# A graph attention layer: maxima of runs on 128 partitions, one-hot comparison with a broadcast operand

### What is the reference?

```python
xn = layernorm(x)
feat = xn @ W_n                                    # 8 heads of 32
el, er = einsum(feat, attn_l), einsum(feat, attn_r)  # 4 types for each head
e = (sum_t(el[src] * mask) + sum_t(er[dst] * mask) + sum_t(em * mask)) / 3
e = where(e > 0, e, 0.2 * e)
e_max = segment_max(e, dst)                        # the maximum over each run of equal dst
a = exp(e - e_max[dst]); a = a / segment_sum(a, dst)[dst]
x = x + segment_sum(feat[src] * a, dst) + mix(xn)  # mix: linear attention over the nodes
x = x + ffn(layernorm(x))                          # eight experts of three layers each
```

### Which lines change?

The running maxima go from 16 partitions with 1024 elements to 128 partitions (2 visits, 8 heads, 8 chunks) with 128 elements. The two scans are then short; what crosses from chunk to chunk is taken by two 32-column transposes, two scans over 31 elements, a transpose back, and two operations that join the carried maxima to the tile. The logits are laid out by visit, head and chunk, so TensorE turns them with one transpose instead of eight, and the maxima back likewise. The penalties for this are tables of 448 entries for each chunk, made on VectorE later in the node phase and stored later. The one-hot selection is a comparison of two tensors, the second of them the node number broadcast along the row, instead of a comparison with a scalar for each partition. The sums have four PSUM banks instead of two. The last four steps of the loop are put in another order. In the node phase 27 groups are fetched ahead instead of 26, the right-hand attention terms are taken with the third product of the attention instead of with the table, and the table is stored two tiles at a time.

```diff
+JHC = 2 * H * C
+Q = 32
+TB = 3 * P + 2 * Q
+TP = P
+TR = 2 * C
+TN = TR * P
...
-PRE = 26
+PRE = 27
 EARLY = 18
...
-            def store_table(t, s):
-
-                pool.wait_ge(trow_ok, t * 2 + 1)
-                if t >= XB:
-                    pool.wait_ge(table_out[t % XB], 16 * (t // XB))
-                pool.dma_start(scr["table"][t], trow[:, t % XR, :]).then_inc(table_out[t % XB], 16)
-
-            tiles(pool, (store_table, 0), unrolled=True)
+            def store_table(n):
+
+                t, m = 2 * n, min(2, NT - 2 * n)
+                pool.wait_ge(trow_ok, t + m)
+                if n >= XB:
+                    pool.wait_ge(table_out[n % XB], 16 * (n // XB))
+                pool.dma_start(scr["table"][t:t + m].rearrange("a p c -> p a c"), trow[:, t % XR:t % XR + m, :]) \
+                    .then_inc(table_out[n % XB], 16)
+
+            for n in range(TPAIRS):
+                store_table(n)
...
                 act.mul(trow[:, t % XR, :], ps_row[t % 4][:, 0:ROW], rstd_x[:, t:t + 1]).then_inc(trow_ok, 1)
-                act.mul(er_f[:, t, :], ps_row[t % 4][:, ROW:ROW + HT], rstd_x[:, t:t + 1]).then_inc(trow_ok, 1)
...
+                act.mul(flat(er_f, t), ps_v[s][:, D:ROW], rstd_x[:, row_of(t)]).then_inc(kept, 1)
...
+            own = d_ext[:, 1:TN + 1].rearrange("p (r n) -> p r n", n=P)
+            NEXT, BACK, CUM, START, CUMB = 3 * P, 3 * P + Q, slice(0, P), slice(P, 2 * P), slice(2 * P, 3 * P)
+
             def short_dst():
-                dve.tensor_copy(d16[:, :], d_lin[:, :]).then_inc(derived, 1)
+                dve.tensor_copy(d16[:, :], d_ext[:, 1:TN + 1]).then_inc(derived, 1)
 
             def run_starts():
-                dve.tensor_tensor(starts[:, :], d_lin[:, :], dp_lin[:, :], ALU.not_equal).then_inc(step, 1)
+                dve.tensor_tensor(tabs[:, :, START], own, d_ext[:, 0:TN].rearrange("p (r n) -> p r n", n=P),
+                                  ALU.not_equal).then_inc(tabled, 1)
+
+            def apart_before():
+
+                dve.tensor_tensor(tabs[:, :, CUM], own, d_ext[:, 0:TN:P].unsqueeze(2).broadcast_to([TP, TR, P]),
+                                  ALU.not_equal).then_inc(tabled, 1)
+                dve.wait_ge(tabled, 2)
+                dve.memset(tabs[:, 0:TR:C, CUM], 1.0).then_inc(tabled, 1)
+
+            def apart_after():
+
+                dve.tensor_tensor(tabs[:, :, CUMB], own, d_ext[:, P + 1:TN + 2:P].unsqueeze(2).broadcast_to([TP, TR, P]),
+                                  ALU.not_equal).then_inc(tabled, 1)
+                dve.wait_ge(tabled, 4)
+                dve.memset(tabs[:, C - 1:TR:C, CUMB], 1.0).then_inc(tabled, 1)
+
+            def chunk_rows():
+
+                dve.wait_ge(tabled, 5)
+                for g in range(2):
+                    rows = slice(g * C, g * C + C)
+                    for to, of in ((NEXT, P - 1), (BACK, 2 * P)):
+                        dve.tensor_copy(tabs[:, rows, to:to + Q].rearrange("p c (a n) -> p c a n", n=C),
+                                        tabs[:, rows, of].unsqueeze(1).unsqueeze(1).broadcast_to([TP, C, Q // C, C])) \
+                            .then_inc(tabled, 1)
 
             def penalties():
-                dve.wait_ge(step, 8)
-                dve.tensor_scalar(pen[:, :], starts[:, :], NEG, None, ALU.mult).then_inc(derived, 1)
+                dve.wait_ge(tabled, 9)
+                dve.tensor_scalar(tabs[:, :, :], tabs[:, :, :], NEG, None, ALU.mult).then_inc(derived, 1)
...
-                  at={14: edge_tables, 16: short_dst, 18: run_starts, 20: penalties, 27: visit_rows, 36: partial(center_qk, 0),
+                  at={14: edge_tables, 16: short_dst, 27: visit_rows, 30: run_starts, 34: apart_before, 44: apart_after, 36: partial(center_qk, 0),
                       38: partial(center_qk, 1), 40: partial(center_v, 0), 42: partial(center_v, 1)}, start=center_weights)
+            chunk_rows()
+            penalties()
...
-                    last = pe.matmul(ps_v[s][:, 0:D], part(xq, t, k), wqkv[:, k, 2 * D:3 * D],
+                    last = pe.matmul(ps_v[s][:, 0:ROW], part(xq, t, k), wqkv[:, k, 2 * D:3 * D + HT],
...
-                sp.dma_start(penr[H * j:H * j + H, s, :], scr["pen"][row_of(g * GE, GE + 1)].rearrange("(a n) -> a n", a=1)
-                             .broadcast_to([H, GE + 1])).then_inc(in_[s], 16)
+                sp.dma_start(tabr[C * H * j:C * H * (j + 1), s, :],
+                             scr["tabs"][row_of(g), :, :].broadcast_to([H, C, TB])).then_inc(in_[s], 16)
...
-        ps_e = ps("ps_e", [P, 1024])
+        ps_e = ps("ps_e", [JHC, 4, P])
         ps_m = ps("ps_m", [P, 512])
         ps_p = ps_m[:, 4 * C * H:6 * C * H]
         ps_o = ps("ps_o", [P, C, P], BF16)
-        ps_s2 = ps("ps_s2", [P, 2, 512])
-        ps_s = [ps_s2[:, i, :] for i in range(2)]
+        ps_s4 = ps("ps_s4", [P, 4, 512])
+        ps_s = [ps_s4[:, i, :] for i in range(4)]
...
-                    act.mul(tmp[:, j, cols], ps_s[j][:, cols], sc[:, j, 1, h:h + 1]).then_inc(tmp_ok, 1)
+                    act.mul(tmp[:, j, cols], ps_s[2 * q + j][:, cols], sc[:, j, 1, h:h + 1]).then_inc(tmp_ok, 1)
...
-                    dve.tensor_scalar(ohT[:, q, j, :], d16r[:, s, j, :], nodeid[:, row_of(k * 2 + j)], None,
+                    dve.tensor_tensor(ohT[:, q, j, :], d16r[:, s, j, :],
+                                      nodeid[:, row_of(k * 2 + j)].broadcast_to([P, GE]),
                                       ALU.is_equal).then_inc(ohT_ok, 1)
...
+            BACK_SCANNED, ENDS_TURNED, CARRIES_SCANNED, CARRIES_TURNED, JOINED_BEFORE = 1, 3, 5, 6, 7
+
             def scans(k, s):
+                crossed = k * JOINED_BEFORE
                 dve.wait_ge(eT_ps, k + 1)
-                dve.tensor_tensor_scan(ps_e[0:2 * H, 0:GE], penr[:, s, 0:GE], ps_e[0:2 * H, 0:GE], NEG,
+                dve.tensor_tensor_scan(ps_e[:, 1, :], tabr[:, s, P:2 * P], ps_e[:, 0, :], NEG,
                                        ALU.add, ALU.max).then_inc(runf_ok, 1)
+                dve.wait_ge(runf_ok, k + 1)
+                dve.tensor_tensor_scan(ps_e[:, 2, ::-1], tabr[:, s, 2 * P:P:-1], ps_e[:, 1, ::-1], NEG,
+                                       ALU.add, ALU.max).then_inc(crossing, 1)
+                dve.wait_ge(crossing, crossed + BACK_SCANNED)
+                for i, at in enumerate((0, P - Q)):
+                    dve.transpose(edges_of[:, i * Q:i * Q + Q], ps_e[:, 2, at:at + Q]).then_inc(crossing, 1)
+                dve.wait_ge(crossing, crossed + ENDS_TURNED)
+                dve.tensor_tensor_scan(carry[:, 1:Q], tabr[:, s, 3 * P:3 * P + Q - 1], edges_of[:, Q:2 * Q - 1], NEG,
+                                       ALU.add, ALU.max).then_inc(crossing, 1)
+                dve.tensor_tensor_scan(carry[:, 2 * Q - 2:Q - 1:-1], tabr[:, s, TB - 1:TB - Q:-1], edges_of[:, Q - 1:0:-1],
+                                       NEG, ALU.add, ALU.max).then_inc(crossing, 1)
+                dve.wait_ge(crossing, crossed + CARRIES_SCANNED)
+                dve.transpose(carried[:, :], carry[:, :]).then_inc(crossing, 1)
+                dve.wait_ge(crossing, crossed + CARRIES_TURNED)
+                dve.scalar_tensor_tensor(ps_e[:, 3, :], tabr[:, s, 0:P], carried[:, Q - 1:Q], ps_e[:, 2, :],
+                                         ALU.add, ALU.max).then_inc(crossing, 1)
                 if not known(k, 1):
                     dve.wait_ge(m_ps, k)
-                dve.wait_ge(runf_ok, k + 1)
-                dve.tensor_tensor_scan(runm[:, ::-1], penr[:, s, GE:0:-1], ps_e[0:2 * H, GE - 1::-1], NEG,
-                                       ALU.add, ALU.max).then_inc(runm_ok, 1)
+                dve.wait_ge(crossing, crossed + JOINED_BEFORE)
+                dve.scalar_tensor_tensor(runm[:, :], tabr[:, s, 2 * P:3 * P], carried[:, Q:Q + 1], ps_e[:, 3, :],
+                                         ALU.add, ALU.max).then_inc(runm_ok, 1)
 
             def differences(k, s):
...
             def last_steps(k, s, q, w, q1):
 
 
-                if k == K - 1:
-                    join(k - 2, q, 0)
                 scans(k, s)
                 at = [slot_of(k, j) for j in range(2)]
                 dve.wait_ge(runm_ok, k + 1)
-                if k == K - 2:
-                    join(k - 2, q, 0)
-                    differences(k, s)
-                    merge(w, q1)
-                    join(k - 2, q, 1)
-                else:
-                    join(k - 2, q, 1)
-                    merge(w, q1)
-                    differences(k, s)
+                join(k - 2, q, 0)
+                if k + 2 < K:
+                    select(k + 2, (s + 2) % SLOTS)
+                    run_ends(k + 2, (s + 2) % SLOTS)
+                differences(k, s)
+                join(k - 2, q, 1)
                 messages(k, s, 0, at[0])
+                merge(w, q1)
                 messages(k, s, 1, at[1])
-                if k == K - 2:
+                if k + 1 < K:
...
-                    pe.wait_ge(runm_ok, k)
```

(100 more changed lines are left out.)

63 lines of the change are left out of this document (29 added, 34 removed).

### Where does the old version spend its time?

The page is one execution under the profiler, slowest core; times in us unless marked ns, Lnnn a source line. Parts: engine busy times, 40 slices in busy tenths (PEclk is TensorE's granted clock), DMA queues, the critical chain, the costliest instruction groups (busy, mean ns, idle before and its releaser), DMA issues. The chain is left out here.

```text
span 3126.0 us, 74943 instructions
## 1 busy us (share of the span) xinstructions
PE 2864.9 (92%) x21342; PEld 2372.5 (76%) x21343; DVE 2634.9 (84%) x4799; ACT 1699.5 (54%) x5754; POOL 1614.5 (52%) x1721
## 2 busy tenths in 40 slices
PE   8996599998999999999999999999499999999999
PEld 6565477777777777777777777777388888888899
DVE  5676699998999998899999999999687777777776
ACT  6552256665666666666666666666443333333343
POOL 3777677777777777777777777775000000000000
PEclk9998799999999999999999999999699999999999
DMA  8678867776677767676767767775210000000000
GB/s 317 214 252 301 308 199 209 201 207 197 203 217 208 204 206 199 199 211 200 210 200 200 209 200 216 205 209 151 85 55 22 21 22 21 22 21 18 18 23 11
DMA packets 275739, 499.69 MB, mean 160 GB/s; under 512 B 80615, under 2 KB 177410, under 8 KB 268816
## 3 DMA queue, kind: packets, MB, share of 16 engines
q0 software_dynamic: 85264, 282.10, 31.1%
q1 hardware_dynamic: 190336, 215.88, 21.5%
HBM read 410.22 MB, written 87.57 MB: 159 GB/s over the span
## 5 line engine op out<-in xcount | busy, mean ns | idle before, releaser
L946 POOL DMA_INDIRECT gat<-scratch_table,idx x1356 | 1307.3, 964 | 419.1 <-issue 409.1
L1344 PE MATMUL ps_s<-msg,oh 128*128 128x272 f32 x3992 | 1023.6, 405 | 105.9 <-ACT tmp L1015 56.0
L1344 PEld LDWEIGHTS ps_s<-msg,oh 128*128 128x128 f32 x3992 | 738.5, 192 | 253.8 <-ACT tmp L1015 106.7
L1024 ACT ACTIVATE acc<-acc,sc 128x33 f32<-128x33 f32 x2000 | 458.8, 340 | 221.0 <-DVE acc L1138 219.3
L1635 ACT ACTIVATE h<-ps_h,fsh,fsc 128x512 f32<-128x512 f32 (+1 forms) x416 | 291.1, 751 | 507.8 <-PE ps_h L1849 507.8
L1151 DVE TENSOR_TENSOR msg<-gat,ps_m 128x2048 f32<-128x2048 f32 x250 | 558.7, 2276 | 0.5 <-ACT ps_m L1030 0.5
L1588 POOL DMA_DIRECT2D out<-y x13 | 9.9, 758 | 896.7 <-DVE y L1803 896.7
L1015 ACT ACTIVATE tmp<-ps_s,sc 128x33 f32<-128x33 f32 x2000 | 386.7, 305 | 17.2
L1004 ACT CAST oh<-ps_o 128x1024 f32<-128x1024 bf16 x250 | 259.3, 1037 | 141.5 <-PE ps_o L1281 131.4
L1678 DVE CAST h_hi<-h 128x1024 fp32r<-128x1024 f32 (+1 forms) x208 | 137.3, 660 | 200.7 <-ACT h L1635 200.5
L1164 DVE TENSOR_TENSOR_SCAN runm<-penr,ps_e 16x1024 f32<-16x1024 bf16 x125 | 284.3, 2274 | 12.8
(11 more groups left out here) (222 smaller groups left out, 5133.0 us busy)
## 6 DMA issues: line engine op xcount, KB each, us to landing
d16r<-scratch_dst SPq DMA_DIRECT2D x250, 256.0 KB
scratch_acc<-acc SPq DMA_DIRECT2D x250, 136.0 KB
scratch_ahead<-stage SPq DMA_DIRECT2D x26, 1152.0 KB, 5.1
gat<-scratch_ahead POOLq DMA_DIRECT2D x26, 1152.0 KB
edge<-in_edge SPq DMA_DIRECT2D x250, 88.0 KB
gat<-scratch_table,idx POOLq DMA_INDIRECT x1356
scratch_table<-stage POOLq DMA_DIRECT2D x49, 144.0 KB, 5.2
xq<-in_xT SPq DMA_DIRECT2D x7, 896.0 KB, 10.5
```

The costliest lines, as they stand in the source:

```text
L946: pool.indirect_dma_start(out=gat[:, s, c, :], out_offset=None, in_=scr["table_rows"], in_offset=bass.IndirectOffsetOnAxis(ap=rows[:, at:a ...
L1024: act.mul(acc[:, new, cols], acc[:, old, cols], sc[:, j, 0, h:h + 1]).then_inc(scaled, 1)
L1344: last = pe.matmul(ps_s[j][:, 0:SUMS], oh[:, s, j, c, :], msg[:, 2 * (s % 2) + j, c, :], start=(c == 0), stop=(c == n - 1), skip_group_che ...
```

### How fast was the old version?

| what | value |
|---|---|
| time, median of 3 runs | 3121.2 us (3118.81 to 3121.29) |
| profiled execution: its time, its span | 3127.9 us, 3126.0 us |
| busy in the span | PE 92%, DVE 84%, ACT 54%, POOL 52% |
| busy from 360 to 2172 us (1812 us) | PE 1656.68, DVE 1681.67, ACT 1148.21, POOL 1368.73 us |
| the two message products of a step (L1151, 128x2048) | 2276 ns each |
| idle time of GpSimd before the gathers L946 (x1356) | 419.1 us, 409.1 of it "issue" |
| first gather of the edge phase, last one | 365.3 us, 2170.3 us |
| end of the edge phase's last join on DVE | about 2212 us |

### What did the forecast say?

GpSimd's issue of gathers was taken to set the edge phase's pace, with VectorE nearly as full. The terms -10 - 20 - 7 + 4 summed to -33 us, giving 3088 us, with a range from 3062 to 3112 us.

### What happened to the run time?

New time over old: 1.0897, so slower.

The changed kernel takes 3400.4 us (median of 4 runs, 3398.5 to 3406.4), the kernel before 3121.2 us in the same session: a ratio of 1.0897, 95% interval 1.0881 to 1.0914. That is 279 us more, where 33 us less were forecast.

A forecast was written before the change was run, and what follows sets the result against it.

The forecast's parts named there:

- slightly lighter afterwards: VectorE in one edge step: scans 1.7 us less, two selections 1.3 us more, staying slightly below GpSimd's 14.4 us.
- The contention: Edge-phase gathers beside a scalar selection run long, 1.08 us; the slower tensor comparison does not cause this: about 20 us less.
- The 27th group: Fetching it ahead takes 8 gathers, 10 us, from the edge phase; the node phase gets them, 4 us more after absorption.
- The last steps: After the last gather of the edge phase, short scans and more banks give 7 us less.
- The strongest rival: Comparison of 2 us or chain over 4 us: VectorE paces 125 steps near 15 us, about 3180 us; slower: 0.07.
- 1.15 forecast: Each of VectorE's two selections in an edge step goes from 0.50 us to about 1.15 us.
- 2.9 forecast: VectorE's crossing chain in an edge step: nine short operations, about 2.2 us, with some 0.7 us of gaps.

### Why was the prediction wrong?

The main cause of the outcome, 279 us more (3400.4 against 3121.2 us), is the one-hot selection as a comparison of two tensors. Put alone into the kernel before, this line took it to 3389.0 us; taken alone out of the changed kernel, it left 3144.6 us. Everything else that was changed costs 22 us together.

1. **Engines' sums were weighed, not the cycle between them.** The prediction held that GpSimd's gathers set the pace at 14.4 us a step, and that VectorE, slightly lighter afterwards, had room. The sum was about right: VectorE's busy time in the changed kernel is 1175 us from 600 to 2100 us, 13.0 us a step, and the step still went to 16.6 us. What bounds it is a cycle through VectorE and TensorE: messages, sums, source terms, logits, two selections, next messages. It took 14.08 us in a step before, level with the gathers, and both selections lie on it: 494 to 503 ns each with a scalar, 1228 ns with a tensor. The scans do not: the kernel before with the slow selection and its long scans needs 16.67 us a step, the changed kernel with short ones 16.57 us. The trace before showed it: in the step from 1225.8 us the source terms ended at 1235.09 us and VectorE, after its scans and a join, took the logits at 1235.40 us. So 0.3 us was all that shorter scans could bring there, and 1.5 us more of selection had to show, but for a few tenths of a us.

2. **TensorE's clock was left out.** The longer selection makes TensorE idle 1.96 us ahead of the sums, up from about 1.1 us; after that the granted clock goes to 0.50, 1.2 GHz, for three to four us in the step, and 16 matmuls of sums take 5.62 us instead of 3.93. With matmuls of zeros in that stretch the clock stayed at 2.4 GHz and the time fell from 3400.4 to 3272.3 us. The Trainium skill, page "TensorE: Matmul & The Clock Gate", section "What's actually happening", says that the throttled state is the default and activity releases it; these rows agree. With the scalar comparison put back the stretch is 1.35 and 1.58 us in the steps read, and the clock stays at 1.0 in them.

3. **The contention had the wrong sign.** Long gathers were put down to the scalar selection, and the tensor comparison was to free GpSimd of 20 us. The mean gather is 964 ns before, 962 ns in the changed kernel with the scalar comparison and 1023 ns with the tensor comparison; in the kernel before with the tensor comparison it is 1019 ns. Read beside the selection, the rows are these, of the changed kernel:

```profile
1196.74 1.22 DVE L1124 TENSOR_TENSOR ohT<-d16r,nodeid 128x1024 bf16<-128x1024 uint16 x1
1196.79 2.00 POOL L991 DMA_INDIRECT gat<-scratch_table,idx  x1 [0.30 <-issue]
...
1198.62 1.23 DVE L1124 TENSOR_TENSOR ohT<-d16r,nodeid 128x1024 bf16<-128x1024 uint16 x1
1199.09 1.58 POOL L991 DMA_INDIRECT gat<-scratch_table,idx  x1 [0.30 <-issue]
...
1200.62 2.28 DVE L1198 TENSOR_TENSOR msg<-gat,ps_m 128x2048 f32<-128x2048 f32 x1
1200.98 0.95 POOL L991 DMA_INDIRECT gat<-scratch_table,idx  x1 [0.31 <-issue]
```

   And these of the kernel before:

```profile
1206.71 0.49 DVE L1078 TENSOR_SCALAR ohT<-d16r,nodeid 128x1024 bf16<-128x1024 uint16 x1
1206.84 1.18 POOL L946 DMA_INDIRECT gat<-scratch_table,idx  x1 [0.30 <-issue]
```

   A gather that starts inside a comparison takes up to 2.00 us in place of 0.95. The first two end 0.83 and 0.82 us after the comparison that they started in, the one of before 0.82 us after the scalar one. So both forms hold a gather up until they end, and the tensor form lasts 1.23 us and not 0.49: that long gathers lie beside the scalar selection was read rightly, that the slower form would not cause them was wrong. From 600 to 2100 us of the changed kernel, 109 gathers start at least 0.09 us after the start and 0.15 us before the end of a comparison; they take 1.49 us on average, and each ends 0.80 to 0.84 us after it. Of 16 such gathers in the kernel before, beside the scalar form, 13 took over 1.0 us, up to 1.20. The message products, which read one tensor in SBUF and one in PSUM, hold none up (0.95 us from 1200.98). The Trainium skill, page "SBUF — State Buffer", section "Who interferes with whom", says that a VectorE instruction with two SBUF inputs contends with a GpSimd instruction that reads SBUF; the rows of the tensor comparison and of the products fit that, as the comparison reads two tensors in SBUF and the gather its list of indices, but no run tried a comparison with one operand elsewhere. It is a second limit: with the clock held up by the matmuls of zeros, GpSimd waits for almost nothing but issue, and its lengthened gathers (1061 ns) account for 15.3 of the 15.46 us of a step.

4. **The 27th group gave what was said and took it back.** Between first and last gather the kernel with the scalar comparison is 10.4 us shorter than before (10 forecast), but its edge phase starts 8.8 us later (4 forecast): the fetches and the store of the last group set the end of the node phase. The first fetch starts 3.9 us earlier (74.2 against 78.1 us), and yet the last one is issued 11.9 us later.

5. **The last steps became longer, not 7 us shorter.** From the start of the last gather to the end of the last join the kernel takes 63.8 us with the scalar comparison and the new order of the last steps, 41.8 us before: 22 us more. With the old order, all else the same, it is 46.8 us, and the time falls by 14 us, from 1.0073 to 1.0029 of before. For the 5 us by which it is still above the kernel before, no run shows the cause.

6. **The strongest rival was given the wrong conditions.** It wanted a comparison of 2 us or a chain of over 4 us, and 3180 us. The comparison takes 1.23 us (1.15 forecast) and the chain 2.66 us (2.9 forecast), so both durations were sized well, and the time went 220 us past the rival's. The error is that of point 1: what a microsecond costs depends on whether it lies on the cycle, not on the engine's sum.

### What carries over to other kernels?

Where two engines hand work to each other in every step, add up the hand-over cycle from the timeline (here products, sums, source terms, logits, selections) before weighing engines by busy time; an operation off the cycle can shrink by four fifths for nothing, and one on it costs its full length. When a wait of TensorE gets longer, look at the granted clock behind it: the wait can cost a second time. An instruction whose second operand becomes a tensor in SBUF can cost twice, in its own length and in how long it holds up a gather of GpSimd.

### What did the runs show of the hardware?

- A comparison of 128x1024 uint16 with a scalar for each partition took 494 to 503 ns; with the same number broadcast as a tensor 1228 ns. The Trainium skill, page "VectorE: DVE Perf Modes", section "The perf-mode tier table (the rule you actually need)", gives `tensor_tensor` on fp32 its lowest mode, 1x, and `tensor_scalar` 2x on fp32 and 4x on bf16. The comparisons here mix uint16 with fp32, and their ratio of 2.4 goes that way.
- In the steps read, the granted clock fell after an idle stretch of TensorE of 1.96 us in a step of 17 us and stayed up after one of 1.07 us in a step of 14 us; it was at 1.2 GHz for three to four us in each of the two steps read.
- Seven added matmuls of 512 columns of zeros in an idle stretch made the kernel 128 us faster.
- A gather that started inside a comparison, of either form, ended 0.82 or 0.83 us after it in the rows above, where a gather by itself took 0.95 us; one that started inside a message product took 0.95 us.
